# A recommendation tower on one core: samples in two orders, and copies rewritten to follow them

## The diff under test

Inside each half block of 64 samples, the features (and with them the grams) now lie in another order than the columns of pairs, dense_T and the output: sample number 16g + q of a half has place 4q + g in the gram's order. A copy of pairs, which takes every fourth sample of the gram, thus writes 16 neighbouring columns, where it wrote every fourth. The copies into feat_T go through the samples in the outer loop and the lookups in the inner one, so that they write runs of 2 to 4 values and read PSUM in steps of a bank's column; the results of two one-hot lookups go in one copy. Two copies reorder between the two orders: that of dense_T into feat_T, and that of the direct dot products into pairs. The host lays out the ids and one of the two copies of the dense rows in the gram's order.

```diff
-    batch, _ = ids.shape
-    nt = batch // P
+    nt = dense.shape[1]
+    batch = nt * P
...
         def copy_group(copy, t, k):
             group = FETCH_GROUPS[k]
-            return copy(feat_T[:, t, :, group[0]:group[-1] + 1].rearrange("d p n -> d n p"),
-                        ps_feat[:, k % 2, 0:len(group), :])
+            return copy(feat_T[:, t, :, group[0]:group[-1] + 1],
+                        ps_feat[:, k % 2, 0:len(group), :].rearrange("d n p -> d p n"))
 
-        def copy_onehot(copy, v, e, t0, t1):
-            return copy(feat_T[:, t0:t1, :, ONEHOT_AT[PHASES[v][e]]],
-                        ps_onehot[:, v % 2, e, t0 * P:t1 * P].rearrange("d (t p) -> d t p", p=P))
+        def copy_onehot(copy, v, t0, t1):
+            n, at = len(PHASES[v]), ONEHOT_AT[PHASES[v][0]]
+            return copy(feat_T[:, t0:t1, :, at:at + n].rearrange("d t p n -> d (t p) n"),
+                        ps_onehot[:, v % 2, 0:n, t0 * P:t1 * P].rearrange("d n b -> d b n"))
...
+        def in_gram_order(columns):
+            return columns.rearrange("d (a q g) -> d a g q", q=GB, g=GS)
+
+        def in_pairs_order(columns):
+            return columns.rearrange("d (a g q) -> d a g q", q=GB, g=GS)
 
         def pick(copy, u, g, r):
             t, a = divmod(u, n_gb)
             src = ps_gram[Q * g:Q * g + NF, buffer_of(u), :, g % GH, r:NSLOT:4].rearrange("j q c -> j c q")
-            p0 = GS * GB * a + g
-            return copy(pairs[Q * r:Q * r + NF, t % 2, :, p0:p0 + GS * (GB - 1) + 1:GS], src)
+            p0 = GB * (GS * a + g)
+            return copy(pairs[Q * r:Q * r + NF, t % 2, :, p0:p0 + GB], src)
...
-            sp.dma_start(idx[:, :], ids.rearrange("(p t) f -> p (t f)", t=nt)).then_inc(idx_in, 16)
+            sp.dma_start(idx[:, :], ids[:, :]).then_inc(idx_in, 16)
...
             def copy_onehot_phase(v):
                 act.wait_ge(onehot_used, n_oc * (v + 1))
-                for e in range(len(PHASES[v])):
-                    last = copy_onehot(nc.scalar.copy, v, e, 0, nt)
-                last.then_inc(onehot_copied, 1)
+                copy_onehot(nc.scalar.copy, v, 0, nt).then_inc(onehot_copied, 1)
...
-                    nc.scalar.copy(feat_T[:, :, :, 0], dense_T[:, :, :]).then_inc(pad_zero, 1)
+                    nc.scalar.copy(in_gram_order(feat_T[:, :, :, 0].rearrange("d t p -> d (t p)")),
+                                   in_pairs_order(dense_T[:, :, :].rearrange("d t p -> d (t p)"))
+                                   ).then_inc(pad_zero, 1)
...
             for t0, t1 in ((0, 1), (1, nt)):
-                for e in range(len(PHASES[v])):
-                    last = copy_onehot(nc.scalar.copy, v, e, t0, t1)
-                last.then_inc(onehot_copied, 1)
+                copy_onehot(nc.scalar.copy, v, t0, t1).then_inc(onehot_copied, 1)
...
-                        nc.scalar.copy(pairs[:, t % 2, N_CHUNK - 1, :], ps_feat[:, 0, 0, :]
+                        nc.scalar.copy(in_pairs_order(pairs[:, t % 2, N_CHUNK - 1, :]), in_gram_order(ps_feat[:, 0, 0, :])
                                        ).then_inc(bank_copied[0], 1)
...
+    samples = np.arange(P).reshape(-1, GS, GB).transpose(0, 2, 1).reshape(-1)
+    ids = np.asarray(inputs["ids"]).reshape(P, -1, NSPARSE)[samples]
+    give("ids", ids.reshape(P, -1))
+    dense = dense.reshape(P, -1, dense.shape[1])
+    give("dense", dense[samples])
+    give("dense_t", dense.transpose(2, 1, 0))
```

More of the change, by code:

```diff
@@ L264, in _ @@
             load_ids(3)
-            sp.dma_start(dense_sb[:, :, :], dense.rearrange("(p t) d -> p t d", t=nt)).then_inc(dense_in, 16)
+            sp.dma_start(dense_sb[:, :, :], dense[:, :, :]).then_inc(dense_in, 16)
             load_table(4)
@@ L664 @@
 FETCHED_TABLES = [FEATURE_AT[n] - 1 for n in FETCHED]
-INPUTS = ["r_dense_features", "ids"] + [f"tbl_{f}" for f in FETCHED_TABLES] + ["W_top2"]
+INPUTS = [f"tbl_{f}" for f in FETCHED_TABLES] + ["W_top2"]
 def kernel(**inputs):
@@ L682 @@
         give(name, inputs[name])
-    ids = np.asarray(inputs["ids"])
-    ids = ids.reshape(P, -1, NSPARSE)[:, :, [f - 1 for f in ONEHOT_FEATURES]]
+    samples = np.arange(P).reshape(-1, GS, GB).transpose(0, 2, 1).reshape(-1)
+    ids = np.asarray(inputs["ids"]).reshape(P, -1, NSPARSE)[samples]
+    give("ids", ids.reshape(P, -1))
+    ids = ids[:, :, [f - 1 for f in ONEHOT_FEATURES]]
     ids = np.ascontiguousarray(ids.transpose(2, 1, 0)).reshape(1, -1)
@@ L694 @@
     dense = np.asarray(inputs["r_dense_features"])
-    give("dense_t", dense.reshape(P, -1, dense.shape[1]).transpose(2, 1, 0))
+    dense = dense.reshape(P, -1, dense.shape[1])
+    give("dense", dense[samples])
+    give("dense_t", dense.transpose(2, 1, 0))
     w1 = np.asarray(inputs["W_top1"])
@@ L704 @@
     out = nc.dram_tensor("out_y", (inputs["ids"].shape[0], 1), F32, kind="ExternalOutput").ap()
-    dlrm_tower(nc, ap["r_dense_features"], ap["dense_t"], ap["ids"], ap["ids_onehot"],
+    dlrm_tower(nc, ap["dense"], ap["dense_t"], ap["ids"], ap["ids_onehot"],
                {f: ap[f"tbl_{f}"] for f in FETCHED_TABLES}, ap["tables_onehot"], ap["w1_sb"], ap["W_top2"], ap["vec"], out)
```

## The program it belongs to

```python
e = jnp.stack([tbl_0[ids[:, 0]], ..., tbl_25[ids[:, 25]]], axis=1)
combined = jnp.concatenate([dense[:, None, :], e], axis=1)            # 512 x 27 x 128
interactions = jnp.einsum('bnd,bmd->bnm', combined, combined)
z = jnp.concatenate([dense, interactions[:, _TRIU_I, _TRIU_J]], axis=1)
h = jnp.concatenate([z, dense], axis=1)                                # 512 x 607
h = jnp.maximum(h @ W_top1 + b_top1, 0.0)                              # 512
h = jnp.maximum(h @ W_top2 + b_top2, 0.0)                              # 256
y = h @ W_top3                                                         # 1
```

## Baseline

| | |
|---|---|
| time, median of 3 runs (lowest to highest) | 117.75 us (116.56 to 118.72) |
| profiled execution: its own time, its span | 116.63 us, 114.5 us |
| busy share of the span | PE 88%, PEld 78%, DVE 60%, ACT 60%, POOL 60% |
| chain that ended last, by engine | PE 70%, ACT 17%, DVE 5%, DMA 3% |
| of it, the copies of pairs (L234) | ACT 14%, DVE 4% |
| granted clock of TensorE, mean | 0.97 |

### Its profile

The page is one execution under the profiler, slowest core; times in us unless marked ns, Lnnn a source line. Parts: engine busy times, 40 slices in busy tenths (PEclk is TensorE's granted clock), DMA queues, the critical chain, the costliest instruction groups (busy, mean ns, idle before and its releaser), DMA issues.

```text
span 114.5 us, 2589 instructions
## 1 busy us (share of the span) xinstructions
PE 100.6 (88%) x1038; PEld 89.7 (78%) x1038; DVE 69.1 (60%) x158; ACT 68.8 (60%) x131; POOL 68.5 (60%) x76
## 2 busy tenths in 40 slices
PE   5599999999999997918999989999889888829992
PEld 4357788888888776918999979999789779829981
DVE  5999999997997400795321996407973222970031
ACT  4175999999999906890345973367913612960200
POOL 3787877877777777677777767777776600000000
PEclk9999999999999999995999999999999999995999
DMA  2999998999798112212112211222211100000000
GB/s 57 269 267 397 379 305 277 312 298 359 251 293 276 47 54 64 50 46 64 53 46 62 63 47 46 69 52 52 62 53 46 46 23 6 0 0 6 0 0 1
DMA packets 6748, 13.72 MB, mean 120 GB/s; under 512 B 1937, under 2 KB 2705, under 8 KB 6737
## 3 DMA queue, kind: packets, MB, share of 16 engines
q1 hardware_dynamic: 4560, 9.11, 24.3%
q0 software_dynamic: 2176, 4.46, 13.9%
HBM read 13.56 MB, written 0.00 MB: 118 GB/s over the span
## 4 chain that ended last, share of the span: by engine, by line
PE 70%; ACT 17%; DVE 5%; DMA 3%; issue 2%; SPq 1%; ACTq 0%; DVEq 0%
PE ps_gram L334 30%; PE ps_h L404 20%; ACT pairs L234 14%; PE ps_gram L374 7%; PE ps_feat L346 6%; DVE pairs L234 4%; DMA stage<-in_tables_onehot 3%; PE ps_h L431 3%; PE ps_feat L404 2%; ACT stage L608 1%; PE ps_h L440 1%; PE ps_feat L431 1%; ACT tbl_hi L614 1%; ACT feat_T L214 1%; ACT feat_T L209 1%
## 5 line engine op out<-in xcount | busy, mean ns | idle before, releaser
L303 POOL DMA_INDIRECT rows<-in_tbl,idx x68 | 67.7, 995 | 21.6 <-issue 20.4
L234 DVE COPY pairs<-ps_gram 27x96 f32<-27x96 f32 x64 | 20.7, 323 | 19.6 <-PE ps_gram L374 10.8
L404 PE MATMUL ps_h<-pairs,w_sb 128*128 128x128 f32 x168 | 24.1, 302 | 6.7 <-ACT pairs L234 4.0
L404 PEld LDWEIGHTS ps_h<-pairs,w_sb 128*128 128x128 f32 x168 | 22.6, 215 | 7.4 <-DVE pairs L234 7.4
L234 ACT COPY pairs<-ps_gram 27x96 f32<-27x96 f32 x64 | 20.8, 325 | 4.3 <-PE ps_gram L374 3.5
L209 ACT COPY feat_T<-ps_feat 128x256 f32<-128x256 f32 (+2 forms) x15 | 12.4, 855 | 17.6 <-PE ps_feat L346 17.5
L478 DVE TENSOR_SCALAR onehot<-ids_all,row_of 128x1024 fp32r<-128x1024 int16 (+1 forms) x35 | 22.0, 695 | 0.0
L334 PE MATMUL ps_gram<-onehot,tbl_hi 128*128 128x512 f32 x72 | 19.7, 425 | 1.4 <-ACT tbl_hi L612 1.2
L334 PEld LDWEIGHTS ps_gram<-onehot,tbl_hi 128*128 128x128 f32 x72 | 14.0, 203 | 5.6 <-issue 1.8
L334 PE MATMUL ps_gram<-onehot,tbl_lo 128*128 128x512 f32 x72 | 17.9, 400 | 0.0
L374 PEld LDWEIGHTS ps_gram<-feat_T 128*59 128x59 f32 x512 | 14.5, 134 | 2.6 <-issue 2.5
(11 more groups left out here) (40 smaller groups left out, 56.4 us busy)
## 6 DMA issues: line engine op xcount, KB each, us to landing
stage<-in_tables_onehot SPq DMA_DIRECT2D x8, 512.0 KB, 6.4
w_sb<-in_w_sb SPq DMA_DIRECT2D x8, 256.0 KB, 5.0
rows<-in_tbl,idx POOLq DMA_INDIRECT x68, 2.6
ids_all<-in_ids_onehot SPq DMA_DIRECT2D x4, 256.0 KB, 6.7
w_sb<-in_W_top SPq DMA_DIRECT2D x1, 512.0 KB, 6.1
stage<-in_tables_onehot SPq DMA_DIRECT2D x1, 384.0 KB, 3.7
dense_T<-in_dense_t SPq DMA_DIRECT2D x1, 256.0 KB, 8.0
dense_sb<-in_r_dense_features SPq DMA_DIRECT2D x1, 256.0 KB, 7.1
```

The costliest lines, as they stand in the source:

```text
L234: return copy(pairs[Q * r:Q * r + NF, t % 2, :, p0:p0 + GS * (GB - 1) + 1:GS], src)
L303: pool.indirect_dma_start(rows[:, t % 2, rows_slot(n), :], None, tables[f][:, :], bass.IndirectOffsetOnAxis(ap=idx[:, c:c + 1], axis=0),). ...
L404: last = nc.tensor.matmul(h1_at(t, m), w1_pair[:, c, m * P:(m + 1) * P], pairs[:, t % 2, c, :], start=False, stop=(c == N_CHUNK - 1), skip ...
```

## A guess before measuring

TensorE sets the pace nearly everywhere but waits once a block for pairs copies; GpSimd's fetches limit the last gram. 1.2 + 0.2 + 1.2 + 0.8 = 3.4 us, from 117.75 to 114.3 us, range 112.5 to 117.2.

## On the chip

The kernel now needs 3.8% less time.

| | before | after |
|---|---|---|
| time, median (lowest to highest) of 4 runs each | 117.26 us (116.56 to 118.72) | 112.57 us (112.32 to 112.66) |
| ratio, 95% interval | | 0.9615 (0.9547 to 0.9684) |
| profiled execution: time, span | 116.63 us, 114.5 us | 112.50 us, 110.4 us |
| mean granted clock in it | 0.97 | 1.00 |

The account below looks back on a forecast made before the run.

Parts of the forecast that it names:

- What the slow copies paid for: Pairs copies: scattered writes charged, not stepped PSUM reads; about 250 ns instead of 325, 1.2 us less a block.
- The rival, that stepped reads cost as much: Pairs and feature copies: stepped PSUM reads cost as much as scattered writes, copies stay as long, 117.5 us; within 2% 0.39.
- What does not reach the end: First three blocks: GpSimd's last fetch lands at 92.5 us, so the last gram can come only 1.2 us earlier.
- The last block's wait: Last block, TensorE's wait for pairs copies: 1.3 us instead of 2.46, a gain of 1.2 us.
- The faster feature copies: Just ahead of the last gram, the only place they matter: about 0.2 us.
- The clock, the term that was mis-sized: Last block's matmuls after the wait: a shorter wait may keep the clock, worth 1.7 us; half counted, 0.8.

## Afterwards

### Why the prediction was right

The forecast was 114.3 us, 3.4 less than the 117.75 that it started from, in a range of 112.5 to 117.2; measured were 112.57 us, inside by less than 0.1 us. The direction and the mechanism were right, and the gain was forecast too small; that the time stayed inside the range at all is in part luck. The main cause of the gain is shorter copies of the products (pairs), and through them the clock: runs of 16 values in place of every fourth took such a copy from 325 ns to 232 on ScalarE and from 323 to 249 on VectorE, this cut TensorE's wait in the last block from 2.46 to 1.14 us, and behind the shorter wait the clock of the profiled execution stayed at its upper level, 2.4 GHz, where it had fallen to the lower, 1.2 GHz. With the pairs copies changed alone the kernel took 113.34 us, with the feature copies changed alone 116.51, against 116.77 before.

- **What the slow copies paid for.** The forecast charged the scattered writes and not the stepped reads of PSUM, and put a pairs copy at 250 ns. Its rows could not show that split: it drew a line through one pairs and one feature copy, and through two points there is always a line. The runs show it. The pairs copy took 232 ns on ScalarE and 249 on VectorE, still reading in steps. The feature copies confirm it: they now read in steps and write runs, and 256 more values cost ScalarE (600 - 393) / 256 = 0.81 ns each, where they had cost (1116 - 638) / 256 = 1.87. The rival, that stepped reads cost as much, falls. The Trainium skill says on SBUF — State Buffer ("Specifications (TRN2)") that SBUF works in lines of 16 bytes, wants at least two hits in a line for full bandwidth, and charges each change of line. This case's copies agree: with every fourth fp32 value, one to a line, a pairs copy took 325 ns, and with runs 232 to 249. The one-hot copies agree most closely: of three copies of 1024 values in runs of two, the two whose runs stay within 16 bytes took 1.12 and 1.13 us, and the one whose runs go over a border of 16 bytes, if feat_T starts at such a border, took 1.98, not far from the 2 x 1.14 us of the two copies in single values that it replaces.
- **What does not reach the end.** The forecast let only 1.2 us of the first three blocks' gain through, since GpSimd's last row fetch lands at 92.5 us whatever TensorE does. So it was: TensorE began layer 1 of the third block 4.0 us earlier (79.47 instead of 83.47), then waited 0.77 and 1.82 us for rows, and the transposes ahead of the last block's gram (its dot products) started 1.0 us earlier, 92.63 instead of 93.66. With 6 of the last block's fetches left out, the changed kernel fell to 109.53 us. Shorter copies were not even needed for this part where the clock held: with the first three blocks' copies scattered again, a run at full clock took 112.49 us, though the median of four was 113.64, since the clock fell in the others; and with the old pairs copies throughout, the last gram started at 93.75 us in an execution whose clock held in the first block. One detail was off: the chain does not go through the last fetch but through the fifth from the end, which lands at 87.5 us and has the end of layer 1, a ReLU and layer 2 behind it before the last transposes; the two ways arrive within 0.3 us of each other, at 92.5 and 92.8.
- **The last block's wait.** Forecast 1.2 us, measured 1.3.
- **The faster feature copies.** Forecast 0.2 us, just ahead of the last gram; between the transposes and the gram 0.2 us went. With the old feature copies put back, the stretch from the last fetch to the last gram was 3.71 us against 3.53. Alone they gave no measurable gain (ratio 0.995, interval 0.984 to 1.007).
- **The clock, the term that was mis-sized.** The forecast counted half of a possible 1.7 us, as a toss. It came nearly in full: the 24 matmul records behind the last wait take 2.94 us instead of 4.54, 1.6 us less. That the clock is a gain by itself is shown by the kernel before with 9 matmuls put into that wait to keep TensorE at work: copies as slow as ever, 2.92 us for the same records. That kernel took 115.50 us against 116.63, a difference that is just at the edge of the noise. With this term whole, the forecast's terms come to 1.2 + 0.2 + 1.2 + 1.7 = 4.3 us; the two profiled executions differ by 1.0 + 0.2 + 1.3 + 1.6 = 4.1.
- **Where the forecast started.** It took its terms from the profiled execution, 116.63 us, and subtracted them from the median, 117.75, which lies 1.1 us higher. So even with the clock kept it came to 113.5, where 116.63 less the same terms is 112.3, and 112.57 was measured. With its fourth run the median of before is 117.26, still 0.6 us above the profiled execution, which is what separates the 4.7 us between the medians from the 4.1 between the executions.
- **What the forecast left out.** The first block has such a clock drop too: its first 12 matmul records took 2.92 us in the trace of before, against 1.59 where the clock held. It isn't in every run. Of 26 runs of the kernel before, taken beside the experiments, the 11 with a mean clock of 0.985 (which in the traces goes with one drop) have a median of 116.3 us, the 15 at 0.956 to 0.970 one of 117.05, 0.8 us more; which of the two drops a run without a trace lacked is not known. With the last wait filled, the one run at 1.00 took 114.09 us and three at 0.985 took 115.37 to 115.64. So that part of the gain is not priced closely.

Not settled: why the clock falls behind a given wait in one run and not in the next. In the first block it fell after 2.71, 2.73 and 2.75 us of idle time in three executions and held after 2.72 in another. One of the four runs of the changed kernel had a mean clock of 0.984 and was the fastest, 112.32 us; where it lost clock is not known, as it left no trace.

### What to carry to other kernels

Let a copy's writes be neighbours in SBUF and its reads of PSUM be stepped, if the two orders are to be had by laying out the inputs; here this took about a quarter off each pairs copy. Short runs pay far more if they stay within 16 bytes: of the one-hot copies in runs of two, those that did took 1.12 and 1.13 us and the one that did not 1.98. Price a wait of TensorE not only by its length but also by the matmuls behind it, which may run at half the clock: here that was worth more (1.6 us) than the shorter wait itself (1.3 us). And before adding up gains over repeated blocks, look for a second stream that runs without pause, as the fetches here: its last items set how early the last block can begin.

### What the runs showed of the hardware

- Stepping through PSUM cost ScalarE nothing that shows: a copy of 128 x 128 values took 276 ns reading in steps of 16 bytes against 284 reading straight on, and one of 27 x 96 took 232 reading in steps of 256 bytes. On VectorE the latter took 249 ns; it has no copy to compare that reads straight on and writes runs.
- Writing in steps of 16 bytes was about as slow as writing in steps of 128. The copies in steps of 128 bytes on ScalarE, 638 ns for 256 values and 1116 for 512, lie on a line of 1.87 ns a value and 160 ns fixed, which gives 339 ns for 96 values; the pairs copies, in steps of 16 bytes, took 325.
- Runs of two values helped ScalarE much only within 16 bytes: 1.12 and 1.13 us for 1024 values where the runs stay within such a line, 1.98 where each goes over a border, if feat_T starts at one.
- Idle times of 1.55 and 1.14 us ahead of layer 1 left the clock at its upper level in the profiled execution, 2.43 and 2.46 us in the last block did not; at 2.71 to 2.75 us in the first block it fell three times and held once.
